# Macaron block: one program for its three stages, and dense down products in three fp32r terms

### Which function is being tuned?

```python
def _ffn(hidden, wg, shared_w1, shared_w2, expert_w1, expert_w2):   # TOPK 8, 64 experts, FFN 768, CAPACITY 160
    def _swiglu(x, w1, w2):
        x1, x2 = jnp.split(x @ w1.T, 2, axis=-1)
        return x1 * silu(x2) @ w2.T
    x = hidden.reshape(T, H)
    shared_out = _swiglu(x, shared_w1, shared_w2)                     # the dense part
    w_topk, idx_topk = jax.lax.top_k(softmax(x @ wg.T), TOPK)
    w_topk = w_topk / w_topk.sum(-1, keepdims=True)
    ...                                   # the first 160 tokens of each expert, in order of token
    combined = zeros.at[token].add(weight * swiglu(x[token], expert_w1[e], expert_w2[e]))
    return shared_out + combined

x = x + 0.5 * _ffn(_layernorm(x), ...)
x = x + _attention(_layernorm(x), ...)    # 16 heads, latent width 32, rotary, causal, projection
x = x + 0.5 * _ffn(_layernorm(x), ...)
```

### What was edited?

`attention` and both `ffn` calls now return their streams, and one block runs them one after the other on each engine. In place of the end of a block, attention's TensorE stream waits for the last weighing of d1 (`y_ready`), its reads of `x1` wait for the last addition as they did, and d2's SyncE and GpSimd streams wait until the last projection of attention is taken from its bank. The dense down products are split into three fp32r terms (`h_hi` w2_hi, `h_hi` w2_lo, `h_lo` w2_hi), and run by piece `f` and then token tile. For this ScalarE copies each hidden piece to `h_hi`, VectorE subtracts it for `h_lo`, and at a stage's start `w2` is split too; GpSimd takes part of the splitting of the weights. `xT` and `h` have one buffer instead of two, and the places of buffers and of expert weights move. The diff is cut to what matters; lines that only change their indentation are left out.

```diff
-                    need(pe, h_ready, b.i * FC + f - 1)
+                need(pe, prod_ready, b.i * FC + f - 1)
                     if f == 0:
                         pe.wait_ge(xT_split, b.i + 1)
-                    if first(b) and f < 2:
-                        pe.wait_ge(w1_split, f + 1)
+                if first(b):
+                    if f == 0:
+                        pe.wait_ge(w1_split, 1)
+                    else:
+                        pe.wait_ge(pool_set, f)
...
-                def downs(b, q):
-                    need(pe, out_ready, 2 * b.i + q - 1)
-                    for t in range(2 * q, 2 * q + 2):
-                        for f in range(FC):
-                            pe_ready = b.i * FC + f + 1
-                            if t == 0:
-                                pe.wait_ge(h_ready, pe_ready)
-                            last = pe.matmul(down[q][:, (t % 2) * C:(t % 2 + 1) * C],
-                                             hT[b.odd][:, f, t * P:(t + 1) * P], w2[:, f, :],
-                                             start=(f == 0), stop=(f == FC - 1))
+            def downs(b, parts):
+                if 0 in parts:
+                    need(pe, out_ready, 2 * b.i)
+                for f in parts:
+                    pe.wait_ge(h_ready, b.i * FC + f + 1)
+                    for t in range(TPB):
+                        for h, w in ((h_hi, w2_hi), (h_hi, w2_lo), (h_lo, w2_hi)):
+                            last = pe.matmul(down[t // 2][:, (t % 2) * C:(t % 2 + 1) * C],
+                                             h[:, f, t * P:(t + 1) * P], w[:, f, :],
+                                             start=(f == 0 and t % 2 == 0 and h is h_hi and w is w2_hi),
+                                             stop=(f == FC - 1 and h is h_lo), skip_group_check=True)
+                        if f == FC - 1 and t % 2 == 1:
                     last.then_inc(down_ready, 1)
...
                 def first_turn(b):
                     up(b, 0)
                     pe.wait_ge(const_in, 16 * N_CONST)
                     logits(b)
-                    up(b, 1)
-                    up(b, 2)
-                    up(b, 3)
-                    pe.wait_ge(w1_split, 3)
+                for f in range(1, FC):
+                    up(b, f)
+                pe.wait_ge(pool_set, FC)
                     ranks(b)
-                    up(b, 4)
+                pe.wait_ge(pool_set, FC + 1)
+                downs(b, [0, 1])
                     turn_x(b.plus(1))
-                    up(b, 5)
+                downs(b, [2])
                     logits(b.plus(1))
-                    downs(b, 0)
-                    downs(b, 1)
+                downs(b, [3, 4, 5])
                     ranks(b.plus(1))
...
                     act.activation(silu[f % 2][:], up2[f % 2][:], ACT.Silu).then_inc(silu_ready, 1)
+                act.wait_ge(prod_ready, b.i * FC + f + 1)
+                act.activation(h_hi[:, f, :], silu[f % 2][:], ACT.Copy).then_inc(h_hi_ready, 1)
...
                 def product(b, f):
                     dve.wait_ge(silu_ready, b.i * FC + f + 1)
-                    need(dve, down_ready, 2 * (b.i - 1))
-                    dve.tensor_tensor(hT[b.odd][:, f, :], up1[f % 2][:], silu[f % 2][:], ALU.mult)\
+                dve.tensor_tensor(silu[f % 2][:], up1[f % 2][:], silu[f % 2][:], ALU.mult).then_inc(prod_ready, 1)
+            def lo(b, f):
+                dve.wait_ge(h_hi_ready, b.i * FC + f + 1)
+                dve.tensor_tensor(h_lo[:, f, :], silu[f % 2][:], h_hi[:, f, :].bitcast(F32), ALU.subtract)\
                        .then_inc(h_ready, 1)
...
                     product(b, 2)
                     if more:
                         route_c(b.plus(1))
+                lo(b, 2)
                     product(b, 3)
                     if more:
-                        lo_xT(b.plus(1))
+                    route_d(b.plus(1))
...
+                lo(b, 3)
                     product(b, 4)
+                if more:
+                    lo_xT(b.plus(1))
...
+                lo(b, 4)
                     product(b, 5)
                     if more >= 2:
                         ln_stats(b.plus(2))
+                lo(b, 5)
...
+            pool.wait_ge(w1_hi_ready, 2)
+            for k in range(1, FC):
+                pool.tensor_tensor(w1_piece(w1_lo[:], [k]), w1_piece(w1, [k]), w1_piece(w1_hi[:], [k]).bitcast(F32),
+                                   ALU.subtract).then_inc(pool_set, 1)
+            pool.wait_ge(const_in, 16 * N_CONST)
+            pool.tensor_copy(tri[:], tri_f[:]).then_inc(pool_set, 1)
+            pool.wait_ge(w1_hi_ready, 3)
+            pool.tensor_tensor(w2_lo[:], w2[:], w2_hi[:].bitcast(F32), ALU.subtract).then_inc(pool_set, 1)
...
                 load_expert(0)
-                load_expert(1)
                 sp.wait_ge(up_ready, NBLK * FC)
-                load_expert(2)
+            load_expert(1)
                 keep_out(Blk(NBLK // 2 - 1, 1))
                 sp.wait_ge(down_ready, 2 * NBLK)
+            load_expert(2)
                 load_expert(3)
...
-                sp.wait_ge(out_kept, 16 * BATCH)
...
+            pe.wait_ge(src_weighed, E)
...
+        def wait_free(eng):
+            wait_taken(eng, ("proj", BATCH - 1, 1))
+            eng.wait_ge(out_kept, 16 * (BATCH - 1))
...
+    with nc.Block() as block:
+        @block.tensor
+        def _(pe):
+            first.on_tensor(pe)
+            second.on_tensor(pe)
+            third.on_tensor(pe)
...
```

More of the change, by code:

```diff
@@ L129, in token_major, with sync, gpsimd, tensor @@
     return dram[bass.ds(i * BLK, BLK), :].rearrange("(t p) n -> p t n", p=P)
+class Stage:
+    def sync(self, part):
+        self.on_sync = part
+    def gpsimd(self, part):
+        self.on_gpsimd = part
+    def tensor(self, part):
+        self.on_tensor = part
+    def scalar(self, part):
+        self.on_scalar = part
+    def vector(self, part):
+        self.on_vector = part
 @dataclass
@@ L140 @@
     xln: object
-    xT: object
+    w1: object
     xT_hi: object
@@ L240, in ffn @@
         erow = sb("erow", [P, NG, CH])
+        with nc.sbuf_tensor(f"{tag}_tri_f", [P, TPB, BLK], F32) as tri_f:
+            pass
         cend_all = sb("cend_all", [P, E, NT])
@@ new lines, in _, with settle, gather_cum, gather_x @@
+        @block.gpsimd
+        def _(pool):
+            if wait_free:
+                wait_free(pool)
+            st = Steps(pool, held)
+            st.step(pool.memset(zrow[:], 0.0))
+            st.step(pool.memset(brow[:], 1.0e9))
+            st.step(pool.memset(e_unused[:], 0.0))
+            pool.wait_ge(w1_hi_ready, 2)
[6 more added lines that the diff above has]
+            pool.tensor_tensor(w2_lo[:], w2[:], w2_hi[:].bitcast(F32), ALU.subtract).then_inc(pool_set, 1)
+            def settle():
+                st.settle()
+                st.step(pool.tensor_tensor(e_unused[:, 0:1], e_unused[:, 1:2], e_unused[:, 2:3], ALU.add))
+            st.settle()
+            def gather_cum(g):
+                pool.wait_ge(cum_idx_ready, g + 1)
+                need(pool, token_ready, g)
+                settle()
+                for j in range(CH):
+                    pool.indirect_dma_start(cum_rows[:, j, :], None, cumtab,
+                                            bass.IndirectOffsetOnAxis(ap=cum_idx[:, j:j + 1], axis=0))\
+                        .then_inc(cum_in, 16)
+            def gather_x(g):
+                pool.wait_ge(x_idx_ready, g + 1)
+                need(pool, e_turned, 2 * g)
+                need(pool, wy_ready, g)
+                settle()
+                for j in range(CH):
+                    pool.indirect_dma_start(x_rows[:, j, :], None, xtab,
+                                            bass.IndirectOffsetOnAxis(ap=x_idx[:, j:j + 1], axis=0))\
+                        .then_inc(x_rows_in, 16)
+            def add_y(g, k):
+                pool.wait_ge(y_ready, g * GRP + k + 1)
+                if k == 0:
+                    pool.wait_ge(y_idx_ready, g + 1)
+                if g == 0 and k == 0:
+                    for b in range(2):
+                        pool.wait_ge(out_kept[b], 16 * (NBLK // 2))
+                need(pool, y_added, 32 * (g * GRP + k))
+                settle()
+                for idx, rows in ((y_idx[g % 2], y[g % 2]), (yt_idx[g % 2], yt[g % 2])):
+                    pool.indirect_dma_start(acc, bass.IndirectOffsetOnAxis(ap=idx[:, k:k + 1], axis=0),
+                                            rows[:, k, :], None, compute_op=ALU.add).then_inc(y_added, 16)
+            pool.wait_ge(pad_kept, 16 * 4)
+            for b in range(2):
+                pool.wait_ge(tables_kept[b], 48 * (NBLK // 2))
+            gather_cum(0)
+            gather_x(0)
+            gather_cum(1)
+            def group(g, more):
+                if more >= 1:
+                    gather_x(g + 1)
+                if more >= 2:
+                    gather_cum(g + 2)
+                for k in range(GRP):
```

(268 more changed lines are left out.)

1843 lines of the change are left out of this document (821 added, 1022 removed).

### What did one profiled run look like?

The page is one execution under the profiler, slowest core; times in us unless marked ns, Lnnn a source line. Parts: engine busy times, 40 slices in busy tenths (PEclk is TensorE's granted clock), DMA queues, the critical chain, the costliest instruction groups (busy, mean ns, idle before and its releaser), DMA issues. The chain is left out here.

```text
span 3626.7 us, 58627 instructions
## 1 busy us (share of the span) xinstructions
PE 3405.1 (94%) x21064; PEld 2878.7 (79%) x21064; DVE 1757.8 (48%) x5881; ACT 1241.4 (34%) x2160; POOL 1420.0 (39%) x1459
## 2 busy tenths in 40 slices
PE   7999999999999779899899999979999999999998
PEld 6888879999999646666666666648888889999998
DVE  5555533232332257777777677745555432333332
ACT  3333311111111135555555565543333311111111
POOL 0000024555554456666666566510000045555553
PEclk9999999999999779999999999989999999999999
DMA  3222258888887256556655655632222377788884
GB/s 123 71 73 77 78 195 289 268 263 265 266 264 267 38 127 148 146 140 149 153 139 142 150 145 143 149 110 79 78 78 78 92 268 265 262 266 266 264 269 136
DMA packets 270752, 614.57 MB, mean 169 GB/s; under 512 B 55792, under 2 KB 178736, under 8 KB 253360
## 3 DMA queue, kind: packets, MB, share of 16 engines
q1 hardware_dynamic: 233136, 553.71, 48.3%
q0 software_dynamic: 37376, 57.71, 8.3%
HBM read 404.02 MB, written 71.99 MB: 131 GB/s over the span
## 5 line engine op out<-in xcount | busy, mean ns | idle before, releaser
L594 PE MATMUL d_up<-d_e_xT,d_held_w 128*128 128x160 f32 x6144 | 866.4, 299 | 1.5 <-ACT d_e_xT L750 1.3
L594 PEld LDWEIGHTS d_up<-d_e_xT,d_held_w 128*128 128x128 f32 x6144 | 842.6, 190 | 3.6 <-issue 2.4
L455 POOL TENSOR_TENSOR d_e_unused<-d_e_unused 128x1 f32<-128x1 f32 x192 | 51.2, 267 | 1532.1 <-DVE d_cum_idx L904 983.4
L1796 DVE CUSTOM_DVE_ANT_0 at_ring<-at_ring,at_mask 128x512 f32<-128x512 f32 (+3 forms) x1024 | 491.0, 510 | 265.2 <-PE at_ring L1477 263.5
L955 DVE TENSOR_TENSOR d_e_hT<-d_up,d_e_silu 128x480 f32<-128x480 f32 x256 | 168.2, 657 | 864.7 <-ACT d_e_silu L759 864.6
L604 PE MATMUL d_down<-d_e_hT,d_held_w 128*128 128x160 f32 x3072 | 440.6, 300 | 6.0 <-DVE d_e_hT L955 2.0
L604 PEld LDWEIGHTS d_down<-d_e_hT,d_held_w 128*128 128x128 f32 x3072 | 423.3, 190 | 12.8 <-issue 12.8
L1630 ACT ACTIVATE at_prob<-at_score 128x512 f32<-128x512 f32 (+1 forms) x704 | 373.2, 561 | 127.1 <-PE at_score L1524 122.9
L759 ACT ACTIVATE d_e_silu<-d_up 128x480 f32<-128x480 f32 x256 | 146.3, 571 | 761.4 <-PE d_up L594 761.4
L1477 PE MATMUL at_ring<-at_stacks 96*128 96x512 f32 (+3 forms) x1024 | 322.9, 370 | 87.2 <-DMA at_stacks<-at_parts 61.3
L1477 PEld LDWEIGHTS at_ring<-at_stacks 96*128 96x128 f32 x1024 | 191.2, 205 | 246.4 <-DMA at_stacks<-at_parts 71.9
(11 more groups left out here) (204 smaller groups left out, 5163.9 us busy)
## 6 DMA issues: line engine op xcount, KB each, us to landing
d_held_w<-in_experts SPq DMA_DIRECT2D x128, 2304.0 KB, 10.1
at_stacks<-at_parts SPq DMA_DIRECT2D x768, 128.0 KB, 2.4
xtab<-d_xln SPq DMA_DIRECT2D x32, 512.0 KB, 3.4
at_rot_ks<-at_lat_k SPq DMA_DIRECT2D x128, 128.0 KB, 2.1
at_rot_qs<-at_lat_q SPq DMA_DIRECT2D x128, 128.0 KB, 2.1
d_xin<-in_x SPq DMA_DIRECT2D x16, 512.0 KB, 5.4
d_xres<-in_x SPq DMA_DIRECT2D x16, 512.0 KB, 4.6
x<-d_xout SPq DMA_DIRECT2D x16, 512.0 KB, 3.1
```

Of the source, the lines that this page charges most:

```text
L594: last = pe.matmul(dst[:, j * CAP:(j + 1) * CAP], e_w1[k][:, c, o:o + P], e_xT[:, c, k, :], start=(c == 0), stop=(c == CC - 1))
L1796: last = dve.tensor_tensor_reduce(w[:, j * width:(j + 1) * width], w[:, j * width:(j + 1) * width], mask[:, BLK - width:BLK], -1.0, 3.0e38 ...
```

### How long did it take before?

| what | before |
|---|---|
| median of three runs | 3631.16 us (3630.6 to 3633.98) |
| profiled execution: its own time, its span | 3628.38 us, 3626.7 us |
| TensorE (PE) busy in the span | 3405.1 us, 94% |
| dense stretch 60 to 300 us: PE, VectorE (DVE), ScalarE (ACT) busy | 239.24, 126.90, 91.07 us of 240.00 |
| granted TensorE clock in that stretch | 1.00 |
| the stretch 1200 to 1250 us (d1 ends, attention begins): PE busy, clock | 33.34 of 50.00 us, 0.71 |
| `d_down` L562, weight loads of it | 1536 matmuls, 346.3 us busy, and 292.9 us |

### What was predicted before the run?

The prediction took TensorE as the bound in the dense stages, busy 239.24 of 240.00 us. It summed 64 us from downs, minus 13 of waits, plus 8 from joins and first blocks: 59 us less, 3572 us, range 3548 to 3606.

### Did it help?

New time over old: 1.0036, so close to no change.

The changed kernel took 3643.02 us (median of 14 runs, 3634.64 to 3648.77), the kernel before 3630.51 us (14 runs beside it, 3627.15 to 3637.19). The ratio is 1.0036 with an interval from 1.0027 to 1.0045: a little slower, where 59 us less had been forecast.

What follows compares the result with a forecast made beforehand.

Steps and rivals of the forecast that it cites:

- The downs shrink from 10.6 to 8.6 us a block: Dense blocks on TensorE: 72 fp32r products at 0.12 us replace 10.63 us of downs, 2.0 us less, 64 us over 32 blocks.
- The split costs VectorE and ScalarE six operations of 0.6 us each: Dense blocks: six subtractions (3.7 us) and six copies (3.6 us) a block; VectorE has room, becoming 20 of 28.8 us.
- The chain of product, copy, subtraction and next SiLU: Dense blocks: fifth up piece and turning after downs wait about 0.4 us a block together, giving 13 us back.
- The strongest other side: Dense blocks: ScalarE and VectorE chain becomes the period, 31.2 us instead of 30.77, about 3637 us; chance of slower 0.05.
- The first blocks gain 1 us: First blocks of the dense stages: they lose their wait for ranks and gain one later, 1 us in all.
- The joins bring 7 us: Between stages: 4 us of TensorE's 9.22 us standstill at attention's start, and d2's load starting about 3 us earlier.

### Why was the prediction wrong?

The forecast was 3572 us, 59 us faster; the time is 3643 us. **The main cause: two orders of issue that came with the change, not the split products.** With the same work, but ScalarE's copy of the second hidden piece behind the exponentials and VectorE's third product ahead of a subtraction, the kernel took 3606.9 us, 36 less. With only the load of the running counts moved ahead of two expert loads, it took 3623.2 us, 20 less. With both it took 3584.2 us (ratio to before 0.9871, from 0.985 to 0.9892), within 12 us of the forecast. By the ratios to the kernel before, timed beside each, the first move is worth 1.10%, the second 0.59% and both 1.65%, so the two causes add.

1. *The downs shrink from 10.6 to 8.6 us a block, priced by attention's products of the same shape at 0.12 us each.* Nearly right: 72 products took 8.73 us, in steps of 0.12 us. But 10.63 us was the recorded duration of the downs, which overlaps what follows; from their start to the start of the turning behind them it was 10.46 us. So a block gained 1.73 us in place of 2.0, about 9 us less over 32 blocks.
2. *The split costs VectorE and ScalarE six operations of 0.6 us each, and they have room.* Right: 0.69 and 0.63 us, and with the orders moved TensorE was busy 237.32 of 240 us of the dense stretch.
3. *The chain of product, copy, subtraction and next SiLU gives back 0.4 us a block, 13 us in all.* This step failed, by its size. In 28 of the 32 blocks the fifth up piece waited 1.30 to 1.47 us (39.8 us together), so a block took 30.41 us, where 29.2 was forecast (30.8 before, less 1.6). The waits were put down as a small sum, without laying the new operations into the streams one by one. There the second piece's copy first waits 0.76 us for its product and takes 0.63. Only then comes ScalarE's longest stretch, two table loads of 1.28 us around the exponentials, and behind that VectorE subtracts for 0.69 us before the product that TensorE waits for. With the copy moved behind the exponentials and the subtraction behind the product, in one run, the wait was gone from nearly all blocks and a block took 29.1 us. That is near the forecast, but by another sum: 1.7 us off the downs and no wait, in place of 2.0 and 0.4.
4. *The strongest other side: the chain over ScalarE and VectorE becomes a block's period, 31.2 us.* It named the right engines, and its time (3637 us) came near the measured one by luck, as it is not what happened. The blocks still became shorter, and the same work in another order left TensorE without a wait. A chain that was the period by its work would not have gone away with a move.
5. *Nothing was put down for the expert loads that the diff moves later.* This step failed too: it is the term that was missing. The weights of two experts were now issued ahead of the running counts on one queue. The counts (1792 KB) landed 20.6 us after their issue, VectorE waited 14.00 us for them, TensorE stood 9.06 us in d1 and 8.15 us in d2, and the 24 products behind the pause took 6.16 us at half clock in place of 3.50. The expert parts became 11.4 and 10.9 us longer. With the counts' load first, VectorE waited 0.89 us and TensorE not at all.
6. *The first blocks gain 1 us.* They lost 11 us: 6.3 in d1 and 4.7 in d2, up to the third ranks. The wait ahead of the first ranks did go (6.03 us before in d1, none after), but more came later. A part of it is GpSimd's share of splitting the weights. While its operations ran, two VectorE operations on 4 values took 1.65 and 3.41 us, and with that work on VectorE they took 0.16 us. The Trainium skill, "SBUF — State Buffer", section "SBUF: two separate sides", says that an operation of VectorE with two inputs in SBUF shares a pair of ports with a GpSimd operation that reads SBUF, and that the later of them is blocked until the earlier ends. The trace agrees: VectorE's two ended at 24.73 and 28.17 us, GpSimd's at 24.71 and 28.15. But that move brought the third ranks only 2.3 us earlier in d1 and 0.5 us in d2. The traces place the rest. Nearly all of the loss lies between the second and the third ranks: 26.83 us in d1 and 25.79 in d2, where it was 21.73 and 21.56. In the new order of the first block TensorE has only 4.6 us of downs between the second block's logits and its ranks (10.6 before), while VectorE routes those logits for 8.3 us. So TensorE stood 4.05 us ahead of the second ranks (0.30 before) and 2.03 us behind them (1.19 before), and over the 10 us from there its granted clock was 0.54 in d1 and 0.66 in d2, where it had been 1.00; the fifth up piece's wait comes on top. No run changes that order, so this cause is read from the traces and not shown.
7. *The joins bring 7 us, 4 at attention's start and 3 at d2's.* Measured 3.3 and 0.2 us. TensorE's set-up for attention did start at once (a wait of 0.95 us in place of 9.22). It then stood for 10.28 us, because VectorE's stream waits for the last addition's result before it makes what the set-up needs next. At d2 the wait ahead of the first turning went from 13.19 to 10.97 us, but the last projection ahead of it took 5.78 us in place of 3.72, at a granted clock of 0.64 in place of 1.00. In the kernel with both moves the joins brought 3.6 and 2.1 us.

With both moves the profiled execution was 44.5 us shorter than the one before, where 59 had been forecast. The largest part of what is left is step 6: the first blocks are still 9.5 us longer than before (5.2 and 4.4), where a gain of 1 us was forecast. Attention, whose code is the same, took 4.6 us more, within its scatter from one trace to another (1149 to 1156 us).

### What carries over to other kernels?

Work that an engine has room for is not free: lay each added operation into its engine's stream, and keep it behind, not ahead of, what the bound engine waits for, above all next to a long stretch like the two table loads here. Price a series by the same measure on both sides, from its start to the start of what follows. When a diff moves a large load on a queue, look at what stands behind it in that queue and who waits for it. Taking away a barrier frees only the engine whose stream has nothing else in it that waits for the same data.

### What did the runs show of the hardware that was not expected?

- VectorE operations on 4 values a partition, of 0.16 us by themselves, took 1.65 and 3.41 us beside GpSimd operations of 2.35 and 3.48 us, and ended within 0.02 us of them. They ended only with GpSimd's operation, however little they had to read.
- A pause of 9.06 us on TensorE cost more than itself: the granted clock over the 6 us behind it was 0.52, and 24 products took 6.16 us where they took 3.49 us without the pause.
- A copy on ScalarE (0.62 us) between the exponentials and the next SiLU brought no table load of its own; the one for SiLU followed it, 1.28 us as before.
